# Both images' products in one matmul, in halves of 64 output channels

## The diff under test

A and B become one unit for the matmuls: each takes the rows of both images (2 x 227 or 2 x 170 columns), and the 128 output channels go in two halves of 64 that alternate, side by side in the array. The order within a stage is chain 0 of both images, chain 1 of both, then R as before. A copy by ScalarE holds one chain of both images instead of both chains of one image. VectorE's `halve`, `rows` and `add_x` run once for both images, and once for R. `rows` of R comes right behind the images' `add_x`, `halve` of the images behind `low` of B. The four small operations `inverse` move from the end of step 2 to step 3, behind `transform` of R; ScalarE's `deviation` moves behind the first copy of stage 2, and each small average of TensorE comes behind the first product of its stage. Both images' rows are waited for before a step's first product (in the first step of all, the first product is made image by image).

```diff
+            def paired(stage, chain, j, images, start):
+                n, kp = TILES[j], j % 2
+                to = lambda side: ps[side * REST:(side + 1) * REST, chain, 0:2 * n * WP]\
+                    .rearrange("p (i c) -> p i c", i=2)[:, images, 0:n * WP - 1]
+                for i, (lhs, rows_) in enumerate(terms(
+                        stage, chain,
+                        lambda s, part, kx: va[:, kp, images, part, s * n * WP + kx:(s + 1) * n * WP + kx - 1],
+                        lambda s, which, kx: st[:, kp, images, which, s * n * WP + kx:(s + 1) * n * WP + kx - 1])):
+                    for side in (0, 1):
+                        mm = nc.tensor.matmul(to(side), lhs[:, side * REST:(side + 1) * REST], rows_,
...
-                        for t in (A, B, R):
-                            if stage == 0 and t != R:
-                                pe.wait_ge(low_ready[t], k + 1)
-                                pe.wait_ge(stacked[j % 2][t], STACK_INC * (2 * n + j // 2 + 1))
-                            if (j, stage, t) == (2, 0, B) and not last:
-                                average(n + 1, 0)
-                            if (j, stage, t) == (2, 2, A) and not last:
-                                average(n + 1, 1)
...
+                        pe.wait_ge(copied[AB_X], STAGES * k + stage + 1)
...
+                            paired(stage, AB_X, j, slice(0, 2), stage == 0).then_inc(products, 1)
+                        if (j, stage) == (2, 0) and not last:
+                            average(n + 1, 0)
+                        if (j, stage) == (2, 2) and not last:
+                            average(n + 1, 1)
+                        pe.wait_ge(copied[AB_Y], STAGES * k + stage + 1)
+                        paired(stage, AB_Y, j, slice(0, 2), stage == 0).then_inc(products, 1)
+                        pe.wait_ge(copied[R], STAGES * k + stage + 1)
+                        single(stage, j).then_inc(products, 1)
...
-                        if stats == 2:
-                            deviation(p)
                         if ahead:
                             high(k + 1, B, par_n, jn)
-                        copy_stage(2, k, A, j)
+                        copy_stage(2, k, AB_X, j)
+                        if stats == 2:
+                            deviation(p)
...
                         if ahead:
                             transform(k + 1, R, *following)
+                        if ahead and j == STEPS - 1:
+                            for step in (1, 2, 3, 4):
+                                inverse(p, step)
                         if behind:
-                            rows(k - 1, A, before[1])
-                            rows(k - 1, B, before[1])
-                            add_x(k - 1, A, *before)
+                            rows(k - 1, PAIRED, before[1])
...
                         if behind:
-                            add_x(k - 1, B, *before)
-                            rows(k - 1, R, before[1])
+                            add_x(k - 1, PAIRED, *before)
+                            rows(k - 1, SINGLE, before[1])
...
                         if behind:
-                            add_x(k - 1, R, *before)
-                        halve(k, A, j)
+                            add_x(k - 1, SINGLE, *before)
                         if ahead:
                             low(k + 1, B, *following)
-                        halve(k, B, j)
-                        halve(k, R, j)
+                        halve(k, PAIRED, j)
+                        halve(k, SINGLE, j)
```

More of the change, by code:

```diff
@@ L75 @@
 A, B, R = 0, 1, 2
+AB_X, AB_Y = 0, 1
+PAIRED, SINGLE = 0, 1
 EARLY, LATE = 0, 1
@@ L113, in preact_conv @@
         st = sb("st", [P, 2, 2, 2, CELLS], F16)
-        prod = sb("prod", [P, 3, STAGES, CHAINS, MAXT * W])
-        rest = sb("rest", [P, 3, CHAINS, MAXT * W])
-        part = sb("part", [P, 2, MAXT, OUT, W])
+        prod = sb("prod", [P, STAGES, CHAINS, 2 * MAXT * W])
+        prod_r = sb("prod_r", [P, STAGES, CHAINS, MAXT * W])
+        rest = sb("rest", [P, CHAINS, 2 * MAXT * W])
+        rest_r = sb("rest_r", [P, CHAINS, MAXT * W])
+        part = sb("part", [P, 2 * MAXT, OUT, W])
         ua = sb("ua", [P, 2, POINTS, KX, CH], F16)
@@ L171, in preact_conv @@
         ps = ctx.enter_context(nc.psum_tensor("ps", [P, 8, 512], F32))
-        STAT = 3 * CHAINS
+        R_BANK = CHAINS
+        STAT = 2 * CHAINS
         x_loaded = [[sem(f"x_loaded{p}{t}") for t in range(3)] for p in range(2)]
@@ L207, in preact_conv @@
         products = sem("products")
-        copied = [sem(f"copied{t}") for t in range(3)]
+        copied = [sem("copied_x"), sem("copied_y"), sem("copied_r")]
         halved = sem("halved")
-        rowed = [sem(f"rowed{t}") for t in range(3)]
-        finished = [sem(f"finished{t}") for t in range(3)]
+        rowed = [sem("rowed_paired"), sem("rowed_single")]
+        finished = [sem("finished_paired"), sem("finished_single")]
         y_stored = [[sem(f"y_stored{p}{t}") for t in range(3)] for p in range(2)]
@@ L217, in preact_conv @@
         SUMS, CENTRED = 10, 8
+        TERMS = 3 * KX + KX + 2
         CREDIT = 16
@@ L313, in body @@
                             for t in (A, B, R):
-                                sp.wait_ge(finished[t], k)
+                                sp.wait_ge(finished[t // 2], k)
                                 store(image - (2 if j == 0 else 0), par if j else 1 - par, t, (j - 1) % STEPS)
@@ L323, in _ @@
             for t in (A, B, R):
-                sp.wait_ge(finished[t], STEPS * PAIRS)
+                sp.wait_ge(finished[t // 2], STEPS * PAIRS)
                 store(IMAGES - 2, 1, t, STEPS - 1)
@@ L341, in average @@
                 mm.then_inc(moments_out, 1)
-            def stage_of_products(stage, t, j):
-                n, kp = TILES[j], j % 2
-                images = (t,) if t != R else (0, 1)
-                couts = slice(0, P) if t != R else slice(P, CH)
-                for chain in range(CHAINS):
[L349 to L370, removed]
@@ new lines, in terms @@
+            def terms(stage, chain, parts, stacks):
+                s = CHAINS * stage + chain
+                for kx in range(KX):
+                    yield ua[:, 0, s, kx], parts(s, 0, kx)
+                    yield ua[:, 1, s, kx], parts(s, 0, kx)
+                    yield ua[:, 0, s, kx], parts(s, 1, kx)
+                for kx in range(KX):
+                    yield ur[:, s, kx], stacks(s, 0, kx)
+                yield ul[:, s], stacks(s, 0, KX - 1)
+                yield us[:, s], stacks(s, 1, 0)
@@ new lines, in paired @@
+            def paired(stage, chain, j, images, start):
+                n, kp = TILES[j], j % 2
+                to = lambda side: ps[side * REST:(side + 1) * REST, chain, 0:2 * n * WP]\
[6 more added lines that the diff above has]
+                        mm = nc.tensor.matmul(to(side), lhs[:, side * REST:(side + 1) * REST], rows_,
+                                              start=(start and i == 0), stop=(i == TERMS - 1),
+                                              skip_group_check=not (start and stage == 0 and images.start == 0))
+                return mm
@@ new lines, in single @@
+            def single(stage, j):
+                n, kp = TILES[j], j % 2
+                for chain in range(CHAINS):
+                    sides = [terms(stage, chain,
+                                   lambda s, part, kx, i=i: va[:, kp, i, part,
+                                                               s * n * WP + kx:(s + 1) * n * WP + kx - 1],
+                                   lambda s, which, kx, i=i: st[:, kp, i, which,
+                                                                s * n * WP + kx:(s + 1) * n * WP + kx - 1])
+                             for i in (0, 1)]
+                    for i_term, both in enumerate(zip(*sides)):
+                        for i, (lhs, rows_) in enumerate(both):
+                            mm = nc.tensor.matmul(ps[i * REST:(i + 1) * REST, R_BANK + chain, 0:n * WP - 1],
+                                                  lhs[:, P:CH], rows_,
+                                                  start=(stage == 0 and i_term == 0), stop=(i_term == TERMS - 1),
+                                                  skip_group_check=stage > 0)
+                return mm
@@ L390, in body @@
                     for stage in range(STAGES):
-                        for t in (A, B, R):
-                            if stage == 0 and t != R:
-                                pe.wait_ge(low_ready[t], k + 1)
-                                pe.wait_ge(stacked[j % 2][t], STACK_INC * (2 * n + j // 2 + 1))
-                            if (j, stage, t) == (2, 0, B) and not last:
-                                average(n + 1, 0)
-                            if (j, stage, t) == (2, 2, A) and not last:
-                                average(n + 1, 1)
[L399 to L402, removed]
+                        if stage == 0:
```

(97 more changed lines are left out.)

## The program it belongs to

```python
def _gn(v, G=32, eps=1e-5):
    g = v.reshape(B_, G, C_ // G, H_, W_)
    m = jnp.mean(g, axis=(2, 3, 4), keepdims=True)
    s = jnp.var(g, axis=(2, 3, 4), keepdims=True)
    return ((g - m) / jnp.sqrt(s + eps)).reshape(v.shape)
...
    patches = ...                      # 3 x 3, padding 1, stride 1
    out = jnp.einsum('bkl,ok->bol', cols, weight) + bias[None, :, None]
...
    x = x + conv(_gn(x), weight, bias)
```

## Baseline

| | |
|---|---|
| time, median of 3 runs | 1505.88 us (1503.08 to 1507.93) |
| profiled execution, its time and its span | 1503.09 us, 1501.3 us |
| granted TensorE clock, mean | 0.999 |
| TensorE matmul busy (PE) | 1439.6 us, 96%, 21648 instructions |
| weight load busy (PEld) | 1372.5 us, 91% |
| VectorE busy (DVE) | 1373.4 us, 91%, 2804 instructions |
| ScalarE busy (ACT) | 912.7 us, 61%, 1538 instructions |
| chain that ended last | PE 83%, DVE 7%, ACT 4%, DMA 2%, issue 2% |
| first matmul of the main loop | at 52.9 us |
| VectorE idle, waiting for ScalarE's `va` (line 485) | 87.5 us in 50 waits |

### Its profile

How to read it: one execution, slowest core, us unless ns; L and a number is a source line. 1 busy time by engine, 2 the same in 40 slices (tenths; PEclk the granted TensorE clock), 3 DMA queues, 4 the chain that set the end, 5 groups by cost and what they waited for, 6 DMA issues and landing times.

```text
span 1501.3 us, 50141 instructions
## 1 busy us (share of the span) xinstructions
PE 1439.6 (96%) x21648; PEld 1372.5 (91%) x21648; DVE 1373.4 (91%) x2804; ACT 912.7 (61%) x1538; POOL 93.5 (6%) x133
## 2 busy tenths in 40 slices
PE   1499999999999999999999999999999999999998
PEld 0399999999999999999999999999999999999997
DVE  7988989989898998989999898998989899898995
ACT  6275573846648385673947658485674947658332
POOL 1010010101001010010101001010000101001000
PEclk9999999999999999999999999999999999999999
DMA  6454738547385654838556374745728456474442
GB/s 184 124 147 119 223 108 232 141 146 210 77 241 132 188 153 127 229 89 247 138 163 181 95 226 128 216 134 139 226 72 259 132 166 170 116 218 116 132 108 90
DMA packets 85086, 238.00 MB, mean 159 GB/s; under 512 B 14720, under 2 KB 14848, under 8 KB 78720
## 3 DMA queue, kind: packets, MB, share of 16 engines
q1 hardware_dynamic: 84864, 234.79, 55.9%
HBM read 79.17 MB, written 77.07 MB: 104 GB/s over the span
## 4 chain that ended last, share of the span: by engine, by line
PE 83%; DVE 7%; ACT 4%; DMA 2%; issue 2%; SPq 1%; POOL 1%; ACTq 0%; DVEq 0%; POOLq 0%
PE ps L367 83%; ACT unread L432 1%; DVE va L668 1%; DMA xt<-x 1%; ACT unread L416 1%; DMA out<-xt 1%; DVE xt L703 1%; DVE diff L633 1%; DVE vr L668 1%; DVE v L657 1%; ACT va L485 0%; DVE rest L677 0%; DVE v L659 0%; DVE v L655 0%; ACT unsummed L439 0%
## 5 line engine op out<-in xcount | busy, mean ns | idle before, releaser
L367 PE MATMUL ps<-va,ua 128*128 128x227 f16 (+3 forms) x13824 | 1088.5, 250 | 18.2 <-DVE va L668 14.0
L367 PEld LDWEIGHTS ps<-va,ua 128*128 128x128 f16 (+1 forms) x13824 | 883.9, 104 | 79.2 <-issue 36.6
L497 ACT ACTIVATE prod<-ps,unscale 128x448 f32<-128x448 f32 (+1 forms) x576 | 325.4, 581 | 353.0 <-PE ps L367 351.0
L367 PE MATMUL ps<-st,ur 128*128 128x227 f16 (+3 forms) x4608 | 486.5, 249 | 0.0
L367 PEld LDWEIGHTS ps<-st,ur 128*128 128x128 f16 (+1 forms) x4608 | 315.3, 103 | 1.9
L367 PE MATMUL ps<-st,ul 128*128 128x227 f16 (+3 forms) x1536 | 288.7, 249 | 0.0
L367 PE MATMUL ps<-st,us 128*128 128x227 f16 (+3 forms) x1536 | 287.9, 249 | 0.0
L668 DVE SCALAR_TENSOR_TENSOR va<-v,rstd,va 128x1008 f16<-128x1008 f32 (+1 forms) x128 | 185.1, 1446 | 87.6 <-ACT va L485 87.5
L485 ACT ACTIVATE va<-v,rstd 128x1008 f16<-128x1008 f32 (+1 forms) x128 | 162.8, 1271 | 120.4 <-DVE v L661 120.4
L703 DVE SCALAR_TENSOR_TENSOR xt<-part,biases,xt 128x896 f32<-128x896 f32 (+1 forms) x192 | 199.1, 1037 | 0.1
L633 DVE TENSOR_TENSOR diff<-xt 128x896 f32<-128x896 f32 (+1 forms) x192 | 186.9, 974 | 0.2
(11 more groups left out here) (74 smaller groups left out, 646.8 us busy)
## 6 DMA issues: line engine op xcount, KB each, us to landing
xt<-x SPq DMA_DIRECT2D x32, 1232.0 KB, 8.9
st<-vr SPq DMA_DIRECT2D x192, 171.1 KB, 3.2
out<-xt SPq DMA_DIRECT2D x64, 448.0 KB, 4.8
st<-vr SPq DMA_DIRECT2D x192, 128.4 KB, 3.0
out<-xt SPq DMA_DIRECT2D x64, 336.0 KB, 4.0
xt<-x SPq DMA_DIRECT2D x32, 616.0 KB, 12.8
out<-xt SPq DMA_DIRECT2D x64, 224.0 KB, 3.0
st<-vr SPq DMA_DIRECT2D x64, 171.0 KB, 3.8
```

The source lines that it names most:

```text
L367: mm = nc.tensor.matmul(ps[at, CHAINS * t + chain, 0:n * WP - 1], lhs, tile_of(i, which, kx), start=(stage == 0 and i_term == 0), stop=(i_ ...
L497: nc.scalar.mul(prod[:, t, stage, :, 0:n * W].rearrange("p b (t c) -> p b t c", c=W), sums[:, :, :, 0:W], unscale[:, c:c + 1])\
```

## Forecast, written ahead of the run

The prediction took TensorE to bound the kernel: savings of 37 us (switches), 19 us (fewer slots) and 7.5 us (averages), in all 63 us, gave 1443 us; with 7 us given back it predicted 1450 us, range 1436 to 1472.

## Timing with the edit

The edit saved 0.5% of the run time.

| | before | after |
|---|---|---|
| time, median of 5 runs each | 1505.88 us (1503.08 to 1507.93) | 1496.62 us (1496.06 to 1500.38) |
| ratio after/before | | 0.995, 95% interval 0.9935 to 0.9964 |
| profiled execution, span | 1503.09, 1501.3 us | 1496.06, 1494.3 us |
| PE busy / DVE busy / ACT busy | 1439.6 / 1373.4 / 912.7 us | 1402.4 / 1347.6 / 912.7 us |
| first matmul of the main loop | 52.9 us | 53.0 us |

A forecast was written before the change was run, and what follows sets the result against it.

The forecast's parts named there:

- the slots: TensorE's matmul stages in the main loop: 37 us saved at switches of output channels, 19 us from 28 fewer slots per stage.
- the switches between 128 and 64 output channels: TensorE, twice in each of 192 stages: 0.096 us too much per switch, 37 us saved with all matmuls at 64 channels.
- fewer slots: TensorE's stages: 28 slots fewer in each of 192 stages, at 3.6 ns fixed cost per instruction, save 19 us.
- TensorE's need decides: Main loop: TensorE hardly waits from 52.9 us on, so the time it needs for each of 192 stages counts.
- the give-back: Both images' rows needed at a step's start: 0.2 us lost in 32 steps, 1 us at the start, 7 us together.
- the averages: Small averages placed behind a product: most of TensorE's waits for GpSimd outside the start go, saving 7.5 us.
- The rival that was named: VectorE, 91% busy, becomes the bound; TensorE waits 1.1 us in each of 64 steps, 70 us, 1513 us; slower: chance 0.05.

## Review

### Why the prediction was wrong

**The cause.** The round of a pair of images (from its first product to the next pair's) had two limits of nearly the same length: TensorE's own stages, 89.3 us, and a chain through VectorE and ScalarE that the change left at about 89 us. The change shortened the first to 85.9 us, and the round went from 89.55 to 89.14 us only. Of these, 6.6 us are VectorE's waits for ScalarE and 82.6 us its work, as all its other time is called here. That the second limit holds was shown from both sides. With single waits of TensorE taken away (a copy put ahead of ScalarE's sum of squares; the rows of the second image, B, needed half a product later; both) the rounds stayed at 89.15, 89.43 and 89.32 us, and the waits turned up elsewhere. With ScalarE's passes for the statistics cut to one row the kernel took 1463.2 us, and with half of VectorE's addition of x for two images left out 1471.9 us, against 1496.6. The two are nearly level: in the kernel after, TensorE still has 73% of the chain that ended last, and 6% with both of its waits taken away. What stays open is how the second limit divides, for with both waits taken away the chain also ran through SyncE's issues, the store and the load of x (5.0, 7.7 and 2.8 us in one round). No run shortened these three alone.

**Right: the slots.** The forecast took 37 us for the switches between 128 and 64 output channels and 19 us for fewer slots, 56 together. Stages of 8.45 and 6.43 us became 8.17 and 6.15, 53.8 us over 192 stages. The Trainium skill (TensorEngine Tiling (Array Packing), Key Properties) says that a change of the tiling mode drains TensorE, and the traces agree in that they show a gap at each change: 0.17 us at a switch against 0.074 for a slot before, and one plain slot in that place after. The Trainium skill (TensorE: Matmul & The Clock Gate, section Wait — 56ns, not 53.3ns?) has a fixed cost of about 2.5 ns per matmul at the full clock. The traces agree that there is such a cost and show it larger: a slot of 170 columns took 3.6 ns more than its columns at 2.4 GHz, and one of 454 columns 193.6 - 189.2 = 4.4 ns.

**Wrong: that TensorE's need decides, with a small give-back.** The forecast that only TensorE's need for a stage counts, with 7 us given back, rested on a TensorE that hardly waited. That it waits for nobody says who is last, and not by how much the next one is behind. The same trace had a warning: VectorE's work took 83.6 us of the 89.55 us round, so a round of 85.9 us left it 2.3 us of waits, where it had 5.9 us, all of them for ScalarE. The busy share of 91% hid this, since its waits looked like reserve. The change showed that they are not, as they went to 6.6 us while TensorE needed 3.4 us less. The largest part doesn't hang on TensorE: before the change 3.8 us per pair were in step 2, behind ScalarE's statistics; after the change 3.1, and just so with each of TensorE's waits removed, and cutting the passes to one row brought them to 2.1.

**Mis-sized: the give-back.** The forecast gave 0.2 us to each start of a step behind a short one and 1 us to the start, 7 us in all. Measured are 3.2 us per pair, about 48 us over 15 pairs: 1.34 at the starts of steps 2 and 0, 0.99 ahead of stage 2 of step 2, 0.66 at the averages and 0.25 in step 1. The first figure assumed that VectorE gains 0.7 us per step from fewer instructions. It gained 1.0 us per pair, 0.25 per step, and its waits grew by 0.6 us per pair on balance: its low part of B now stands right behind an addition, with no `halve` between, and waits 0.42 us for ScalarE in steps 1 and 3; its wait for the high part of R (channels 128 to 191 of both images) grew from 0.16 to 0.83 us; and the waits in step 2 fell from 4.4 to 3.1.

**Mis-sized: the averages.** Taking the small averages behind a product was to bring 7.5 us, the waits for GpSimd outside the start. Only 0.7 us of those lay there: two waits, of 15.3 and 6.8 us, come ahead of the main loop in both kernels, and the forecast took off only the longer. And a small matmul over 128 output channels now stands in a stream of 64, and costs 0.31 us where it had cost 0.10. With the averages in two halves of 64 it cost 0.13, and the kernel was no faster (1501.0 us), since the round is not TensorE's.

**The rival that was named was the right mechanism at the wrong price.** VectorE that can't follow, becomes the bound and has both images' rows late was priced at 1.1 us of TensorE's time per step and 1513 us, as a way to become slower. TensorE's losses came to 3.2 us per pair, 0.8 per step, not all of them for late rows, and left a gain. A limit that stands just below the measured round caps the gain; it doesn't turn it into a loss.

**The trace has its own control.** In the last pair no statistics are made and no x is loaded, and there the kernel after lost 0.1 us in 11 stages, against 3.2 us in the 12 stages of a middle pair. This doesn't tell the statistics from the loads, and from step 2 on VectorE has less to do there too.

### What to carry to other kernels

Before a saving on the busiest engine is counted, work out the round of the next engine too: its work plus the waits that don't hang on the busiest engine, transfers that stand in its round included. The round can fall no further than to the longer of the two (here TensorE's own need fell by 3.4 us per pair, and the round by 0.4, to that of VectorE and ScalarE). And when a wait is taken away and the time stays while another wait grows, stop moving waits and shorten the work of the chain that sets the round: here 3.3 us of VectorE's work per pair brought 25 us, and 1 us of TensorE's wait brought none.

### What the runs showed of the hardware

- Two matmuls of 64 output channels that share the same moving rows (454 columns, other weights) ran side by side as those with the same weights and other rows did: 14 pairs in 2.71 us, 193.6 ns a pair.
- Four matmuls of 6 columns and 128 output channels cost 0.31 us between matmuls of 64 channels and 0.10 us between matmuls of 128; eight of 64 channels between matmuls of 64 cost 0.13 us.
- VectorE's merged instructions saved less than the sum of their busy times said: busy fell by 25.8 us, the work within the rounds by 1.0 us per pair, 16 us, as the gaps under 0.15 us between its instructions grew from 0.1 to 0.7 us per pair.
